# Edge aggregate of a graph network in two matmuls of two heads each, softmax for eight tiles at a time, and rank masks in pieces

### Which function is being tuned?

```python
Q = (h @ Wq.T + bq).reshape(-1, H, DH)
K = (h @ Wk.T + bk).reshape(-1, H, DH)
V = (h @ Wv.T + bv).reshape(-1, H, DH)
scores = jnp.einsum('ehd,egd->ehg', Q[src], K[tgt]) / jnp.sqrt(jnp.float32(DH))
attn = jax.nn.softmax(scores, axis=-1)
msg = jnp.einsum('ehg,egd->ehd', attn, V[tgt]).reshape(-1, HID)
msg = msg + Ee[et]
proj = msg @ Wo.T + bo
return jax.ops.segment_sum(proj, src, num_segments=n_nodes)
```

### What does the change do?

It has three parts. The aggregate of a tile is two matmuls of two heads each, 128 by 128; of each result the two diagonal blocks of 64 by 64 are wanted, and VectorE adds both, so a pair has four `add`s, each waiting for the one before it, in place of two. The softmax runs for four pairs (eight tiles) at a time, in operations twice as wide, and the aggregate comes seven pairs after the scores instead of four. In the rank stage the masks of the next 13 columns are built in four pieces between the ranks of these 13, and the permuting matmuls stand between the ranks too. Two semaphores are merged into others (not shown). Runs of removed lines, which stand in the listing above, are left out.

```diff
...
+PART = ((0, 3), (3, 6), (6, 9), (9, CH))
+MOVES = (2, 3, 6, 9, 12)
...
-LAG = 4
+LAG = 7
+GP = 4
+GT = PAIRS // GP
+GL = -(-LASTP // GP)
+EG = (NTURN - 1) * GT + GL
...
+            def types_of(b, k0, n):
                 dve.tensor_tensor(
                     oh_sy[:, b, 0:n, :], iotab[:, 0:SY].unsqueeze(1).to_broadcast([P, n, SY]),
                     sy_f[:, ds(k0, n)].unsqueeze(2).to_broadcast([P, n, SY]), ALU.is_equal)
...
+
+            def windows_of(b, k0, part, n):
+                k, end = part
+                if k < n:
+                    m = min(end, n) - k
+                    ins = dve.tensor_tensor(
+                        oh_win[:, b, k:k + m, :], iotab[:, :].unsqueeze(1).to_broadcast([P, m, NW]),
+                        win_f[:, ds(k0 + k, m)].unsqueeze(2).to_broadcast([P, m, NW]), ALU.is_equal)
+                    ins.then_inc(S.ohwin_ready, 1)
+
+            def slots(c, b, k0, n, n_next):
                 for k in range(n):
                     e = c * CH + k
+                    if k in [p[0] for p in PART]:
+                        dve.wait_ge(S.ohwin_ready, c * len(PART) + k // 3 + 1)
                     dve.wait_ge(S.rank_ready, e + 1)
                     dve.tensor_tensor_reduce(out=junk[:, k % 2, :], in0=bank[4 + (b + k) % 2][:, 0:NW], in1=oh_win[:, b, k, :],
                                              scale=1.0, scalar=0.0, op0=ALU.mult, op1=ALU.add,
                                              accum_out=rank[:, b, k:k + 1]).then_inc(S.rank_read, 1)
+                    if n_next and k == 1:
+                        types_of(1 - b, k0 + CH, n_next)
+                    if n_next and k in (2, 5, 8, 11):
+                        windows_of(1 - b, k0 + CH, PART[k // 3], n_next)
...
-            with nc.vector.Fori(0, NCH // 2) as i:
+            types_of(0, 0, CH)
+            for part in PART:
+                windows_of(0, 0, part, CH)
+            with nc.vector.Fori(0, NCH // 2 - 1) as i:
                 for b in range(2):
-                    slots(2 * i + b, b, (2 * i + b) * CH, CH)
-            slots(NCH, 0, EF, 1)
+                    slots(2 * i + b, b, (2 * i + b) * CH, CH, CH)
+            slots(NCH - 2, 0, EF - 2 * CH, CH, CH)
+            slots(NCH - 1, 1, EF - CH, CH, 1)
+            slots(NCH, 0, EF, 1, 0)
...
-                def best(p, at):
-                    dve.wait_ge(S.score_done, at[p])
+                def best(q, at):
+                    m = q % GP
+                    dve.wait_ge(S.score_done, at[q])
                     dve.tensor_reduce(
-                        sc[:, p // 2 % 2, 2 * (p % 2):2 * (p % 2) + 2], bank[p % 3][:, :].rearrange("p (t g s h) -> p t g h s", t=2, g=H, s=W),
+                        sc[:, 2 * m:2 * m + 2], bank[q % 3][:, :].rearrange("p (t g s h) -> p t g h s", t=2, g=H, s=W),
                         AX.X, ALU.max).then_inc(S.score_read, 1)
 
...
+                def largest(g, n, at):
+                    dve.wait_ge(S.score_read, at[GP * g + n + 3])
+                    dve.tensor_reduce(mx[:, 0:2 * n], sc[:, 0:2 * n].rearrange("p t g h -> p t h g"), AX.X, ALU.max).then_inc(S.chain_m, 1)
+
+                def shifted(n, ready):
+                    dve.wait_ge(S.chain_m, ready)
+                    dve.tensor_tensor(sx[:, 0:2 * n], sc[:, 0:2 * n], mx[:, 0:2 * n].unsqueeze(2).to_broadcast([P, 2 * n, H, H]),
                                       ALU.subtract).then_inc(S.exp_in, 1)
 
...
+                def weights(n, done, ct):
+                    dve.wait_ge(S.exp_out, done)
+                    dve.reduce_sum(sm[:, 0:2 * n], ex[:, 0:2 * n].rearrange("p t g h -> p t h g"), AX.X).then_inc(S.chain_z, 1)
+                    dve.wait_ge(S.chain_z, ct[0])
+                    dve.reciprocal(rc[:, 0:2 * n], sm[:, 0:2 * n]).then_inc(S.chain_m, 1)
+                    dve.wait_ge(S.chain_m, ct[1])
+                    dve.tensor_tensor(at_s[:, 0:2 * n], ex[:, 0:2 * n], rc[:, 0:2 * n].unsqueeze(2).to_broadcast([P, 2 * n, H, H]),
                                       ALU.mult).then_inc(S.chain_z, 1)
...
+                    dve.wait_ge(S.chain_z, ct[1])
+
+                def spread(i, p):
+                    m = p % GP
+                    b, u = m // 2, 2 * (m % 2)
                     dve.tensor_tensor(
...
+                        att[:, b, u:u + 2].rearrange("p t s g h -> p t s (g h)"),
+                        at_s[:, 2 * m:2 * m + 2].rearrange("p t g h -> p t (g h)").unsqueeze(2).to_broadcast([P, 2, W, H * H]),
+                        onehot[:, ds(i * TILES + 2 * p, 2), :].unsqueeze(3).to_broadcast([P, 2, W, H * H]),
                         ALU.mult).then_inc(S.att_ready, 1)
 
                 def windows(i):
                     dve.load(wreg, wid[0:1, ds(i * TILES, TILES)])
 
-                def add(p, u, at, q):
-                    if u == 0:
+                def add(p, u, r, at, q):
+                    if (u, r) == (0, 0):
                         dve.wait_ge(S.agg_done, at[q + PAIRS - LAG])
                         dve.wait_ge(S.chain_b, at[q + 1])
+                    elif (u, r) == (0, 1):
+                        dve.wait_ge(S.chain_a, at[q])
+                    elif (u, r) == (1, 0):
+                        dve.wait_ge(S.chain_c, at[q])
                     else:
-                        dve.wait_ge(S.chain_a, at[q])
+                        dve.wait_ge(S.chain_d, at[q])
                     w = dve.snap(wreg[2 * p + u], min_val=0, max_val=NW - 1)
                     a = acc[:, ds(w, 1), :].squeeze(1)
+                    o = u * P + r * DH
                     dve.tensor_tensor(a.rearrange("p (h s) -> p h s", h=H),
-                                      bank[5 + p % 3][u * DH:(u + 1) * DH, 0:DH].rearrange("p (s h) -> p h s", h=H),
-                                      a.rearrange("p (h s) -> p h s", h=H), ALU.add).then_inc(S.chain_a if u == 0 else S.chain_b, 1)
+                                      bank[5 + p % 3][r * DH:(r + 1) * DH, o:o + DH].rearrange("p (s h) -> p h s", h=H),
+                                      a.rearrange("p (h s) -> p h s", h=H), ALU.add,
+                                      ).then_inc({(0, 0): S.chain_a, (0, 1): S.chain_c, (1, 0): S.chain_d, (1, 1): S.chain_b}[u, r], 1)
 
                 def turn(i, first, last):
...
                     steps = LASTP if last else PAIRS
...
+                    at = [dve.snap(l * EP + i * PAIRS + p + 1) for p in range(2 * PAIRS - LAG)]
+                    gt = [dve.snap(l * EG + i * GT + g + 1) for g in range(GT)]
+                    before = None if first else dve.snap(l * EG + i * GT)
+                    ct = [dve.snap((l * EG + i * GT) * 2 + k + 1) for k in range(2 * GT)]
+                    ct_before = None if first else [dve.snap((l * EG + i * GT) * 2 + k - 1) for k in range(2)]
+
+                    for q in range(steps):
+                        g, m = q // GP, q % GP
+                        n = min(GP, steps - GP * g)
+                        if m == 0 and g:
+                            dve.wait_ge(S.exp_in, gt[g - 1])
+                        elif m == 0 and not first:
+                            dve.wait_ge(S.exp_in, before)
+                        best(q, at)
+                        if m == 0 and g:
+                            weights(GP, gt[g - 1], ct[2 * g - 2:2 * g])
+                        elif m == 0 and not first:
+                            weights(GP, before, ct_before)
+                        if q == LAG:
                             windows(i)
...
+                        if q >= LAG or not first:
+                            add((q - LAG) % PAIRS, 0, 0, at, q)
+                        if g or not first:
+                            spread(i, q - GP)
+                        if q >= LAG or not first:
+                            add((q - LAG) % PAIRS, 0, 1, at, q)
+                        if m == n - 1:
+                            largest(g, n, at)
+                        if q >= LAG or not first:
+                            add((q - LAG) % PAIRS, 1, 0, at, q)
+                        if m == n - 1:
+                            shifted(n, ct[2 * g])
+                        if q >= LAG or not first:
+                            add((q - LAG) % PAIRS, 1, 1, at, q)
 
                 turn(0, True, False)
...
+                for p in range(LASTP - GP, GP + LASTP - LAG):
+                    spread(NTURN - 1, p)
+                weights(LASTP - GP * (GL - 1), dve.snap(l * EG + EG), [dve.snap((l * EG + EG) * 2 + k - 1) for k in range(2)])
                 for p in range(LAG):
+                    if LASTP - LAG + p == 0:
+                        windows(NTURN - 1)
                     for u in range(2):
-                        add(LASTP - LAG + p, u, at, p)
+                        for r in range(2):
+                            add((LASTP - LAG + p) % PAIRS, u, r, at, p)
+                    if GP + LASTP - LAG + p < LASTP:
+                        spread(NTURN - 1, GP + LASTP - LAG + p)
...
```

(132 more changed lines are left out.)

### Where does the old version spend its time?

The page is one execution under the profiler, slowest core; times in us unless marked ns, Lnnn a source line. Parts: engine busy times, 40 slices in busy tenths (PEclk is TensorE's granted clock), DMA queues, the critical chain, the costliest instruction groups (busy, mean ns, idle before and its releaser), DMA issues.

```text
span 4027.5 us, 103152 instructions
## 1 busy us (share of the span) xinstructions
PE 3494.8 (87%) x32589; PEld 2734.2 (68%) x32590; DVE 2769.0 (69%) x7737; ACT 2186.7 (54%) x6734; POOL 2487.8 (62%) x2501
## 2 busy tenths in 40 slices
PE   5888868888888898888888889888888888859998
PEld 2444547777777666777777765777777776649998
DVE  6777448888888846888888864888888885341111
ACT  3888755555555545555555545555555552224443
POOL 3778137777777526777777732777777771224443
PEclk9877979999999989999999989999999997769999
DMA  2000235555552025555555003555555302236665
GB/s 72 0 1 0 83 121 154 166 145 151 145 152 54 1 97 161 152 164 154 146 148 144 0 27 126 154 156 161 144 145 154 88 0 93 88 114 180 182 182 124
DMA packets 231293, 456.26 MB, mean 113 GB/s; under 512 B 90095, under 2 KB 134012, under 8 KB 222862
## 3 DMA queue, kind: packets, MB, share of 16 engines
q0 software_dynamic: 161376, 322.67, 30.1%
q1 hardware_dynamic: 69822, 132.43, 9.8%
HBM read 562.97 MB, written 47.19 MB: 151 GB/s over the span
## 4 chain that ended last, share of the span: by engine, by line
DVE 31%; PE 25%; issue 18%; DVEq 7%; ACT 4%; POOL 1%; DMA 1%; ACTq 0%; POOLq 0%
DVE sc L747 12%; DVE arena L797 6%; PE bank L1622 5%; PE bank L1634 5%; DVEq L787 3%; DVE sm L764 2%; ACT ex L1204 2%; DVE rc L769 2%; DVE sx L758 2%; PE bank L1466 2%; PE bank L1393 2%; DVE at_s L774 2%; PE bank L1422 2%; DVE att L780 2%; DVEq L795 2%
## 5 line engine op out<-in xcount | busy, mean ns | idle before, releaser
L523 POOL DMA_INDIRECT arena<-kv_d,gidx x1764 | 1830.8, 1038 | 564.8 <-issue 420.4
L1422 PE MATMUL bank<-qbd,kt_s 128*128 128x128 f32 x7056 | 998.9, 286 | 277.9 <-ACT kt_s L1199 271.6
L1422 PEld LDWEIGHTS bank<-qbd,kt_s 128*128 128x128 f32 x7056 | 913.8, 196 | 424.9 <-ACT kt_s L1199 411.9
L780 DVE TENSOR_TENSOR att<-at_s,arena 128x512 f32<-128x512 f32 x882 | 610.5, 693 | 90.8 <-DVE at_s L774 76.3
L1432 PE MATMUL bank<-att,arena 128*64 128x64 f32 x14112 | 619.1, 231 | 20.9 <-DVE att L780 9.6
L1204 ACT ACTIVATE ex<-sx 128x64 f32<-128x64 f32 x441 | 113.0, 256 | 960.0 <-DVE sx L758 902.1
L1432 PEld LDWEIGHTS bank<-att,arena 128*64 128x64 f32 x14112 | 498.1, 141 | 175.2 <-issue 143.4
L747 DVE TENSOR_REDUCE sc<-bank 128x32 f32<-128x512 f32 x882 | 568.8, 686 | 58.9 <-PE bank L1422 45.4
L1409 PE MATMUL bank<-ident,arena 128*128 128x128 f32 x3528 | 551.0, 279 | 31.8 <-DMA arena<-kv_d,gidx 30.9
L1199 ACT ACTIVATE kt_s<-bank 128x512 f32<-128x512 f32 x882 | 519.2, 589 | 32.9 <-PE bank L1409 27.5
L797 DVE TENSOR_TENSOR arena<-bank,arena 64x64 f32 x1764 | 392.7, 223 | 170.6 <-PE bank L1432 100.2
(11 more groups left out here) (239 smaller groups left out, 4233.4 us busy)
## 6 DMA issues: line engine op xcount, KB each, us to landing
arena<-in_pack SPq DMA_DIRECT2D x56, 1030.0 KB, 5.1
arena<-kv_d,gidx POOLq DMA_INDIRECT x1764, 3.5
kv_d<-arena SPq DMA_DIRECT2D x50, 256.0 KB, 2.0
xin<-hid_d SPq DMA_DIRECT2D x75, 128.0 KB, 2.0
arena<-in_w SPq DMA_DIRECT2D x8, 1024.0 KB, 6.2
kv_d<-arena SPq DMA_DIRECT2D x5, 1280.0 KB, 5.2
hid_d<-arena SPq DMA_DIRECT2D x50, 128.0 KB, 2.0
rec_d<-arena POOLq DMA_INDIRECT x241, 2.1
```

The costliest lines, as they stand in the source:

```text
L523: pool.indirect_dma_start(kv[:, t // UB, t % UB, :], None, kv_d, bass.IndirectOffsetOnAxis(gidx[:, h, t - h * HT:t - h * HT + 1], 0), boun ...
L780: dve.tensor_tensor(att[:, q, u:u + 2].rearrange("p t s g h -> p t s (g h)"), at_s[:, q, u:u + 2].rearrange("p t g h -> p t (g h)").unsque ...
L1422: ins = mm(bk[:, o:o + P], kt_s[:, p % 2, u, c, :], qbd[:, p % 4, u, :], start=False, stop=(c == KC - 1), skip_group_check=True)
```

### How long did it take before?

| | before |
|---|---|
| median of 3 runs | 4026.75 us (4020.51 to 4038.78) |
| profiled execution, own time | 4029.35 us |
| span of its profile | 4027.5 us |
| TensorE (PE) busy | 87% |
| VectorE (DVE) busy | 69% |
| ScalarE (ACT) busy | 54% |
| GpSimd (POOL) busy | 62% |
| TensorE clock granted, mean | 0.932 |

### Faster or slower?

Run time went up by 10.1%.

The changed kernel takes 4437.67 us (median; 4430.46 to 4441.2) beside 4029.62 us for the kernel before: a ratio of 1.1008, with a 95% interval of 1.0993 to 1.1022. It is 10.1% slower, some 408 us. The span of its profile is 4437.4 us.

A forecast was written before the change was run, and what follows sets the result against it. VectorE was taken to bound the edge phases: +1.5 us per four pairs over 220 groups, about +330 us, less 25 to 35 us from the rank stage, made about 4320 us, stated as 4300 us, range 4150 to 4385.

The forecast's parts named there:

- VectorE sets the pace, and what is added to its stream is added to the time: Edge phases: VectorE's loop takes 10.74 us for four pairs, its few idle stretches mostly hand-overs between its own instructions.
- Eight more adds of 0.223 us for four pairs, +1.78 us: VectorE in the edge phases: the change adds eight block adds of 0.223 us for four pairs, +1.78 us.
- Six of the sixteen adds start 0.17 us late, +1.0 us: Edge phases: six adds wait for the add before and take a register address, each 0.17 us late, +1.0 us.
- TensorE stays under that pace: Edge phases: TensorE, which also gets wider matmuls, stays just under VectorE's pace.
- The rank stage gives 25 to 35 us back: Rank stage: mask and permuting-matmul waits, about 35 us each and overlapping, go; nearly full ScalarE and GpSimd limit the gain.
- Sum +1.5 us for four pairs, 4300 us, at most 4385 us: Edge phases: VectorE's terms sum to +1.5 us in 10.74; over 220 groups of four pairs, about +330 us.
- five small softmax operations: VectorE's softmax: ten small operations, about 2.45 us, become five of about 0.30 us, -0.95 us for four pairs.
- idle ahead of the others: VectorE in the edge phases: fewer hand-overs in the softmax give back about 0.3 us for four pairs.
- 20 us were taken off: Edge phases: part of the adds' 0.17 us late starts may be hidden, so about 4320 us became 4300 us.

### Why the kernel is slower, and where the forecast of 4300 us fell short

The main cause is the second add of every tile on VectorE, which sets the pace of the edge phases. With the wide matmuls kept and the second adds left out the kernel took 3891.13 us, with them 4437.67 us; with the narrow matmuls of before and four adds for a pair it took 4430.44 us, and with the narrow matmuls and two adds 3892.69 us. So the second adds are worth about 540 us whichever matmuls feed them, and the matmuls next to nothing (less than 8 us). The other two parts of the change are gains: the rank stage in pieces -48 us alone, the softmax for four pairs about -86 us on top. With two adds VectorE waits for others, and by the traces GpSimd's gathers of keys and values set the pace, at 10.7 us for four pairs; so the 540 us are what the second adds cost beyond the gathers' pace, and the 86 us what the gathers leave of the softmax's gain.

- *VectorE sets the pace, and what is added to its stream is added to the time.* Right for what was added, as those four runs show.
- *Eight more adds of 0.223 us for four pairs, +1.78 us.* Right: they cost 0.223 us each after the change too.
- *Six of the sixteen adds start 0.17 us late, +1.0 us.* Right: between 700 and 1300 us adds waited 46.3 us for adds in 45.25 rounds, 1.02 us each.
- *TensorE stays under that pace.* Right; between 700 and 1400 us of the changed kernel its wide matmuls wait 131.2 us for VectorE's adds.
- *The rank stage gives 25 to 35 us back, since ScalarE and GpSimd are nearly full there.* Too little: it gave 48 us alone.
- *Sum +1.5 us for four pairs, 4300 us, at most 4385 us.* This is the step that failed: the mechanism was right, the sum of VectorE's work too small. It is +2.05 us, by these terms, from the profiles between 700 and 1300 us before and after (busy or idle time of each group, divided by the rounds of four pairs, 53.5 before and 45.25 after):

(`best` is the wide reduction of the scores, `spread` lays the softmax weights out over the nodes of a window.)

| VectorE, us for four pairs | before | after | difference | forecast |
|---|---|---|---|---|
| adds, busy | 1.79 | 3.56 | +1.78 | +1.78 |
| five small softmax operations | 2.48 | 1.68 | -0.80 | -0.95 |
| `best` | 2.58 | 2.76 | +0.19 | 0 |
| `spread` | 2.78 | 2.80 | +0.02 | 0 |
| idle ahead of adds | 0.70 | 1.99 | +1.29 | +1.0 |
| idle ahead of the others | 0.87 | 0.46 | -0.41 | -0.3 |
| all | 11.21 | 13.26 | +2.05 | +1.5 |

The 0.55 us that the sum missed are 0.19 for `best`, put at nothing, 0.18 of idle time, 0.15 of the small operations and 0.02 of `spread`. The lines are of `spread`, `best`, the adds and a small reduction before the change, then of the adds, `best` and the small reduction after it:

```profile
L780 DVE TENSOR_TENSOR att<-at_s,arena 128x512 f32<-128x512 f32 x215 | 148.9, 693 | 22.1 <-DVE at_s L774 18.8
L747 DVE TENSOR_REDUCE sc<-bank 128x32 f32<-128x512 f32 x214 | 137.9, 686 | 3.3
L797 DVE TENSOR_TENSOR arena<-bank,arena 64x64 f32 x429 | 95.5, 223 | 37.7 <-PE bank L1432 23.3
...
L753 DVE TENSOR_REDUCE mx<-sc 128x16 f32<-128x64 f32 x107 | 28.3, 264 | 3.7
```

```profile
L819 DVE TENSOR_TENSOR arena<-bank,arena 64x64 f32 x725 | 161.3, 223 | 90.1 <-DVE arena L819 46.3 <-PE bank L1478 16.9 <-DVE at_s L790 14.7
...
L771 DVE TENSOR_REDUCE sc<-bank 128x32 f32<-128x512 f32 x181 | 125.1, 691 | 7.8 <-issue 2.7
L777 DVE TENSOR_REDUCE mx<-sc 128x32 f32<-128x128 f32 x45 | 17.0, 378 | 1.4
```

The two small reductions went from 0.264 to 0.38 us and the reciprocal from 0.253 to 0.353 us, where the forecast took 0.30 us: doubling cost 0.10 to 0.11 us, not the 0.06 us scaled down from the wide reduction. (The two small elementwise operations did cost 0.06 us more, 0.23 to 0.29 us.) Two `best`s in a row overlapped before and took 1.29 us together, so that 214 of 0.686 us filled only 137.9 us; each took 0.69 us alone once other work stood between them. The idle time grew by 0.88 us in all, not 0.7: the wait for the softmax weights, 18.8 us ahead of `spread` in 53.5 rounds before (0.35 us each), was not halved with the number of softmaxes but moved to an add, 14.7 us in 45.25 rounds (0.32 us each). Then 20 us were taken off because part of the late starts might be hidden; the 1.02 us show nothing hidden. With 220.5 rounds, 2.05 us make 452 us, and 4027 + 452 - 48 = 4431 us, close to the 4437.67 us measured. The forecast started from 10.74 us for four pairs, read from one stretch of the trace; the mean over these 600 us was 11.21, but the sum, made of differences, does not use it.

The late start of an add has its own lines in the chain of the changed kernel, read from 1008.73 us on (start, length, what; DVEq is VectorE's queue, L816 the line that takes the window's number from a register):

```profile
1008.73 0.24 DVE arena L819
1009.00 0.08 DVEq L816
1009.07 0.05 issue
1009.12 0.23 DVE arena L819
```

An add ends, and only then does the queue read the register with the window's number (0.08 us) and start the next add. The Trainium skill, in "VectorE: DVE Perf Modes", section "The DRAIN you can't avoid", says that a semaphore between chained operations of VectorE, eight copies in its measurement, costs nothing extra. The trace agrees for the reciprocal of the softmax and the product behind it, whose addresses are fixed: they followed the one they waited for by 0.03 to 0.04 us (1.6 us of idle time ahead of each in 45 rounds). It does not for these adds, which start 0.16 to 0.17 us late.

### What carries over to other kernels?

Before work is moved from one engine to another, ask which one sets the pace in that stage: here eight narrow matmuls for a pair, 0.69 us, became four wide ones of 1.13 us on an engine that did not set the pace, and the price was one more add for each tile on the engine that did. When an instruction stream is the limit, count its instructions, the late start of each that waits for its predecessor with an address from a register, and the pairs of neighbours that lose their overlap; read the cost of a wider operation from one of the same kind and near size. A bundle of changes hides its parts: two of the three here were gains, 3.3% together, under a loss four times as large (about 540 us against 134).

### What did the runs show of the hardware?

A scatter of GpSimd, 0.96 us as a rule, took 2.48 us while VectorE built a bf16 mask of 2,600 columns in one instruction. The timeline of the kernel before (the first line is VectorE's mask, the others are scatters):

```profile
214.75 2.86 DVE L685 TENSOR_TENSOR arena<-iotab,arena 128x2600 bf16<-128x2600 bf16 x1
215.97 2.48 POOL L504 DMA_INDIRECT rec_d<-arena  x1 [0.30 <-issue]
...
218.75 0.96 POOL L504 DMA_INDIRECT rec_d<-arena  x1 [0.30 <-issue]
```

This scatter ended 0.84 us after the mask. Of the 241 scatters of that kernel 55 overlap such a mask and took 0.95 to 3.82 us; none of the others took over 0.98 us. With the mask in pieces of 0.78 us, 134 scatters overlap one: some 50 of them took 1.2 to 1.8 us, the others 0.95 to 1.1 us, and the 241 scatters together took 251.3 us in place of 291.6. The Trainium skill, in "SBUF — State Buffer", section "Who interferes with whom", says that a VectorE instruction with two inputs in SBUF contends with a GpSimd instruction that reads SBUF. The mask has two such inputs, and the scatter's data lie in SBUF; the long scatters fit that, though no run here varied the mask's inputs or its type alone. How the 48 us of the rank stage divide between shorter scatters and the waits of TensorE and ScalarE that are gone was not tried.
